# Cross-attention kernel: a bias-and-split of k one max reduction later, the shift's matmuls one score earlier

### What is the reference?

```python
# x: (32, 56, 128), ctx: (32, 1500, 128)
k = split_heads(ctx @ Wk + bk)
v = split_heads(ctx @ Wv + bv)
q = split_heads(layernorm(x) @ Wq + bq)
attn = softmax(einsum('bhqd,bhkd->bhqk', q, k) / sqrt(8), axis=-1)
x = x + (attn @ v, heads joined) @ Wo + bo
# only one expert has a gate that isn't zero (expert 1, top-k of fixed logits)
x = x + relu(layernorm(x) @ W1[1] + b1[1]) @ W2[1] + b2[1]
```

### Which lines change?

The third k_lo unit of a batch is made ahead of the first reduction of the last slot (reduction 19) in place of ahead of the tenth reduction of the middle slot (reduction 18). In the last slot, `shift_rows` is issued ahead of score 6 in place of score 7.

```diff
-    K_LO_AT = {(1, 2): 0, (1, 7): 1, (1, 9): 2}
+    K_LO_AT = {(1, 2): 0, (1, 7): 1, (LAST, 0): 2}
...
-                        if slot == LAST and n == 7 and inside(b, 1):
+                        if slot == LAST and n == 6 and inside(b, 1):
                             shift_rows(b1_)
                         if inside(b):
                             score(b, SU * slot + n)
```

### What does the profiler show before the change?

How to read it: one execution, slowest core, us unless ns; L and a number is a source line. 1 busy time by engine, 2 the same in 40 slices (tenths; PEclk the granted TensorE clock), 3 DMA queues, 4 the chain that set the end, 5 groups by cost and what they waited for, 6 DMA issues and landing times.

```text
span 845.8 us, 29936 instructions
## 1 busy us (share of the span) xinstructions
PE 796.0 (94%) x10221; PEld 680.4 (80%) x10221; DVE 673.4 (80%) x1322; ACT 555.7 (66%) x1116; POOL 435.6 (52%) x692
## 2 busy tenths in 40 slices
PE   4789999999999999999999999999999999999988
PEld 2568888888888888888888888888888888888776
DVE  5687788887888888778878887788888877888854
ACT  3357676676676766767667677676666766767653
POOL 6764465664445656544455565444556654455000
PEclk9699999999999999999999999999999999999998
DMA  6556565556655655566565546655655556555101
GB/s 168 135 147 144 145 153 148 131 130 149 156 125 133 157 141 133 131 152 147 133 147 146 135 109 159 153 139 139 147 146 130 130 146 155 129 131 125 29 3 43
DMA packets 59487, 112.11 MB, mean 133 GB/s; under 512 B 20258, under 2 KB 43172, under 8 KB 59460
## 3 DMA queue, kind: packets, MB, share of 16 engines
q1 hardware_dynamic: 47172, 100.72, 48.9%
q0 software_dynamic: 12288, 11.03, 5.2%
HBM read 26.02 MB, written 0.92 MB: 32 GB/s over the span
## 4 chain that ended last, share of the span: by engine, by line
PE 85%; ACT 6%; DVE 4%; issue 2%; DMA 1%; ACTq 1%; SPq 0%
PE ps L467 23%; PE ps L498 20%; PE ps L513 19%; PE ps L455 7%; ACT probs L668 5%; PE ps L428 5%; PE ps L443 2%; PE ps L444 2%; PE ps L446 2%; DVE mx L851 2%; PE ps L613 1%; PE ps L522 1%; DVE probs L793 1%; PE ps L621 1%; PE ps L474 1%
## 5 line engine op out<-in xcount | busy, mean ns | idle before, releaser
L668 ACT ACTIVATE probs<-ps 125x448 f32<-125x448 f32 x768 | 376.0, 545 | 187.6 <-PE ps L498 186.1
L851 DVE TENSOR_REDUCE mx<-ps 112x1 f32<-112x500 f32 x768 | 470.0, 670 | 36.7 <-PE ps L467 29.9
L467 PE MATMUL ps<-k_pack,q_mx 96*112 96x500 f32 x768 | 320.5, 420 | 2.4 <-DVE mx L851 1.3
L498 PEld LDWEIGHTS ps<-q_pack,k_pack 128*125 128x125 f32 x1536 | 265.8, 188 | 63.6 <-ACT probs L668 34.3
L498 PE MATMUL ps<-q_pack,k_pack 128*125 128x224 f32 x1536 | 289.4, 278 | 23.3 <-ACT probs L668 21.6
L356 POOL DMA_DIRECT2D q_mx<-q_diag x384 | 189.8, 502 | 7.0 <-issue 6.3
L513 PE MATMUL ps<-probs,v_ext 125*32 125x112 f32 (+1 forms) x6144 | 167.1, 261 | 0.0
L467 PEld LDWEIGHTS ps<-k_pack,q_mx 96*112 96x112 f32 x768 | 136.1, 178 | 32.4 <-issue 17.9
L513 PEld LDWEIGHTS ps<-probs,v_ext 125*32 125x32 f32 (+1 forms) x6144 | 142.7, 104 | 19.0 <-issue 7.6
L332 POOL CAST q_pack<-q_mx 96x896 fp32r<-96x896 f32 x32 | 29.7, 929 | 208.2 <-PE ps L498 204.4
L320 POOL TENSOR_TENSOR c_lo<-ctx_t,c_hi 128x500 fp32r<-128x500 f32 x93 | 117.1, 1259 | 17.1 <-POOL c_hi L317 16.9
(11 more groups left out here) (86 smaller groups left out, 471.4 us busy)
## 6 DMA issues: line engine op xcount, KB each, us to landing
k_pack<-k_hi SPq DMA_DIRECT2D x256, 125.0 KB, 2.4
ctx_rows<-in_ctx_dram SPq DMA_DIRECT2D x32, 672.0 KB
k_pack<-k_lo SPq DMA_DIRECT2D x128, 125.0 KB, 2.4
k_pack<-k_hi SPq DMA_DIRECT2D x256, 62.5 KB, 2.0
q_mx<-q_diag POOLq DMA_DIRECT2D x384, 28.0 KB, 1.7
k_pack<-k_lo SPq DMA_DIRECT2D x128, 62.5 KB, 2.0
ctx_rows<-in_ctx_dram SPq DMA_DIRECT2D x32, 78.0 KB
x_sb<-in_x_dram SPq DMA_DIRECT2D x1, 896.0 KB, 5.4
```

What stands on the lines that cost most here:

```text
L467: mm(ps[0:PC, X_BANK[n % len(X_BANK)], 0:UC], q_mx[:, b1_.par, p // 2, PC * (p % 2):PC * (p % 2) + PC], k_pack[0:3 * R, b1_.par, p // 2, U ...
L498: last = mm(ps[0:KP, banks[n % len(banks)], GC * g:GC * g + GC], k_pack[:, b.par, 2 * half + g, KP * t:KP * t + KP], q_pack[:, b.par, 2 * ...
L668: nc.scalar.activation(probs[0:KP, 2 * (t % RING) + half], ps[0:KP, score_banks(b)[n % len(score_banks(b))], 0:HALF], ACT.Exp, scale=SCALE ...
L851: vec.tensor_reduce(mx[:, n % PAIRS, n // PAIRS:n // PAIRS + 1], ps[0:PC, X_BANK[n % len(X_BANK)], 0:UC], AX.X, ALU.max).then_inc(max_redu ...
```

### What were the times without the change?

| | |
|---|---|
| median of three runs | 847.38 us (846.83 to 847.55) |
| profiled execution: its time, its span | 847.55 us, 845.8 us |
| TensorE matmul (PE) | 796.0 us busy, 94% |
| TensorE weight load (PEld) | 680.4 us, 80% |
| VectorE (DVE) | 673.4 us, 80% |
| ScalarE (ACT) | 555.7 us, 66% |
| GpSimd (POOL) | 435.6 us, 52% |
| granted TensorE clock | 0.988 |
| one max reduction (line 851), 768 of them | 670 ns mean |
| one k_lo (line 869), 96 of them | 728 ns mean |
| chain that ended last | PE 85%, ACT 6%, DVE 4% |

### Did it help?

Slower: a run takes 0.99% more time than it did.

The changed kernel takes 855.99 us (median of four runs, 854.20 to 856.95) against 847.46 us before (846.83 to 847.79): a ratio of 1.0099, 95% interval 1.0081 to 1.0117, or +8.5 us. It is slower, as forecast, but by half of the forecast +17.9 us, and it lies 0.01 us under the range of 856 to 870. The profiled span grew from 845.8 to 853.0 us; the granted clock is 0.990 against 0.988, so TensorE's speed is not the difference.

The account below looks back on a forecast made before the run. The prediction took TensorE, busy 94% of the span, to set the pace. From 847.4 us, +24.7 for the later k_lo and -6.8 for the earlier shift_rows gave 865.3 us, predicted as 865, range 856 to 870 us.

Parts of the forecast that it names:

- The late k_lo stalls TensorE at turn_sums: At turn_sums in each batch: VectorE idles for a product, reduces, ends k_lo about 409.3; turn_sums starts some 0.9 us late.
- The stall is 0.85 us a batch, 24.7 us in all: At turn_sums: some 0.9 us late less about 0.05 us, net 0.85 us for 29 batches, +24.7 us.
- 0.05 us for the max product behind `turn_sums`: Behind turn_sums: the max product no longer waits, so about 0.05 us of the delay comes back.
- Nothing downstream absorbs the delay: After turn_sums: the batch's attends, scores, exponentials and shift all follow it, so the net 0.85 us stays.
- The early shift_rows fits into TensorE's idle time and the next batch's first score comes 0.22 us earlier, -6.8 us: Before the last but one score: shift_rows fills 0.69 us idle, copies end earlier; 0.22 us for 31 batches, -6.8 us.
- The larger term: The later k_lo's delay at turn_sums: net 0.85 us for 29 batches, +24.7 us.
- the smaller: The earlier shift_rows' gain at the next batch's first score: 0.22 us for 31 batches, -6.8 us.
- The other side that I named: At turn_sums: VectorE has unseen slack, k_lo costs nothing, only shift_rows counts, 840.6 us; chance of faster 0.05.

### Why was the prediction right in direction and wrong in size?

The main cause of the slowdown is the order of k_lo and one max reduction on VectorE. TensorE waits for the third k_lo before `turn_sums` (two short matmuls that turn the sums of the previous batch), in every one of 29 batches, and the change put a reduction ahead of that k_lo, number 18, whose product TensorE finishes late. With this edit alone the kernel took 864.1 us against 848.0, +16.1 us (interval +15.5 to +18.4), and the trace of TensorE's waits shows 16.3 us at `turn_sums` that were not there before. With the change as it is but `turn_sums` moved behind two of the four attends (the products of exponentials and values), so that k_lo was ready in time, the kernel took 847.2 us in place of 856.0.

- *The late k_lo stalls TensorE at turn_sums: right.* I had the third k_lo ending 3.5 us after the start of the second; it ended at 609.24 - 605.73 = 3.51. VectorE's idle time for the product was there too, 0.29 us.
- *The stall is 0.85 us a batch, 24.7 us in all: wrong in size, and this is the step that missed.* It measured 0.56 us a batch by the medians (16.1 us over 29 batches) and 0.59 us by the length of a step in the trace. I took the weight load of `turn_sums`, at 408.47, for TensorE's own position and measured the delay from there, 0.9 us. But the matmul behind that load started at 408.69: TensorE was still in max product 20 for 0.22 us. The matmul was delayed by 0.76 us only. The Trainium skill, page "TensorE: Matmul & The Clock Gate", section "Step-by-step: what each phase is for", says that TensorE can pull a weight load ahead of matmuls in flight while the matmuls keep their order; the trace agrees, with the load 0.22 us ahead of its matmul before and 0 us after, when nothing was in flight. Then I gave back 0.05 us for the max product behind `turn_sums`, which had been waiting for reduction 18 itself. The two stood 0.30 us apart before and 0.18 us after, so 0.12 us came back. That leaves 0.76 - 0.12 = 0.64 us at this product and 0.62 us at score 22, the last but one of the batch, in the step looked at. Its wait was 0.60 us; the next step's was 0.53 us, the two alternate, and their mean is 0.56.
- *Nothing downstream absorbs the delay: right.* Five microseconds later score 22 was still late by 0.62 us.
- *The early shift_rows fits into TensorE's idle time and the next batch's first score comes 0.22 us earlier, -6.8 us: right in mechanism, somewhat small.* With that edit alone the kernel took 838.9 us, -9.1 us or 0.29 us a batch. I took the 0.23 us that the profile shows as TensorE's idle time; from the start of the value products to the score, matmul to matmul, the change took 1.09 us down to 0.81, 0.28 us. VectorE's three copies were the last thing that score waited for, although the profile put its wait down to an exponential: with ScalarE's copy moved behind the exponential that the score needs, so that this one ended 0.9 us before the score started and not 0.4, the time stayed at 848.1 us. After the change the score follows the value products with no wait.
- *The sum.* I had +24.7 - 6.8 = +17.9 us. The parts measure +16.1 - 9.1 = +7.0 us, the whole +8.5 us (interval +6.9 to +9.9). The larger term was too large by 8.6 us and the smaller too small by 2.3 us, and both errors put the forecast too high. Together they are 10.9 us, and the whole came out 9.4 us below the forecast change; the range of 856 to 870 was too narrow for it.
- *The other side that I named, that only the early shift would count, 840.6 us, did not happen.* The wait for k_lo was real. What it would have looked like is the kernel with the early shift alone, 838.9 us.

Left open: why the wait at `turn_sums` alternates from step to step. It arises behind k_lo: in two neighbouring steps of the changed kernel k_lo ended 0.86 us after the start of max product 20 in both, but `turn_sums` started 0.13 us after that end in one and 0.05 us in the other. Of the 8.3 us by which the kernel with `turn_sums` inside the attends stays above the early shift alone, 7.0 us are seen on TensorE, 0.24 us more in each step between max products 20 and 22; whether the other 1.3 us are more than the spread of the runs (837.9 to 839.9 us for the early shift alone) is not shown.

### What carries over to other kernels?

When two operations of one engine are swapped, list what waits for each, and which of the two waiters comes first in the order of the engine that sets the pace; the operation whose waiter comes first goes first. Here both sides were measured. With `turn_sums`, which needs k_lo, first in TensorE's order, k_lo behind reduction 18 cost 16.1 us. With the max product that needs reduction 18 first, and `turn_sums` behind two attends, k_lo ahead of that reduction took 854.6 us and k_lo behind it 847.2. Measure the delay from the row of the matmul that is held, not from its weight load, and ask which wait right behind the new one it makes unnecessary. An edit that fills an idle gap on the pacing engine need not gain anything there: with `shift_rows` moved into the gap, it was 0.95 us from score 22 to the value products before and after. Look at what it lets end earlier, here the copies that the next batch's first score needs.

### What was not expected of the hardware?

Cutting the attends in two for `turn_sums` was not free. In one step of the kernel with the early shift alone, the 64 matmuls of 125 x 112 took from 598.15 to 599.82, 1.67 us to the next product, in one piece. In the kernel with `turn_sums` between the attends they took 0.90 + 0.91 = 1.81 us in two pieces, and `turn_sums` itself 0.36 us to the next attend, against 0.31 us to the next product where it stood ahead of them. From max product 20 to max product 22 that made 2.86 us in place of 2.62.
